# Gate weights in both partition halves for the spreads, and other orders of work in attention

**Profile.** One profiled execution on the slowest core, in us unless ns is written; L12 is line 12 of the kernel. 1 busy time (PEld: TensorE's weight loads), 2 busy tenths in 40 slices (PEclk: granted clock), 3 DMA queues, 4 the chain that ended last, 5 costly groups with the idle time before them and its releaser, 6 DMA issues.

```text
span 298.5 us, 6117 instructions
## 1 busy us (share of the span) xinstructions
PE 268.5 (90%) x2509; PEld 126.3 (42%) x2509; DVE 192.3 (64%) x361; ACT 190.6 (64%) x222; POOL 125.8 (42%) x89
## 2 busy tenths in 40 slices
PE   0899999998778698897989999999999999999975
PEld 0754425255454465564766323323233323242425
DVE  2274587957898687777879658677752665291153
ACT  1123716479666877779986886777677567667610
POOL 1003420786998683983912223530732022340330
PEclk9999999999999999999999999999999999999995
DMA  7999992001000100000000000001000000001001
GB/s 169 273 338 347 252 166 42 18 11 30 0 2 1 37 2 0 2 2 3 2 2 2 0 3 0 0 2 36 2 0 0 25 13 0 2 3 35 0 2 35
DMA packets 18263, 13.90 MB, mean 47 GB/s; under 512 B 7836, under 2 KB 17438, under 8 KB 18236
## 3 DMA queue, kind: packets, MB, share of 16 engines
q1 hardware_dynamic: 13588, 9.06, 13.0%
q10 hardware_dynamic: 4648, 4.46, 5.4%
HBM read 11.68 MB, written 1.05 MB: 43 GB/s over the span
## 4 chain that ended last, share of the span: by engine, by line
PE 65%; ACT 9%; DVE 7%; POOL 6%; DMA 5%; issue 5%; SPq 2%; POOLq 0%; DVEq 0%; ACTq 0%
PE ps L1811 19%; PE ps L1791 10%; PE ps L1793 5%; DMA xs<-x_dram 5%; PE ps L1582 5%; PE ps L1386 4%; POOL xs L1324 4%; PE ps L1601 3%; PE ps L1821 3%; ACT xs L633 3%; ACT xs L650 3%; PE ps L1553 2%; DVE mpart L948 1%; PE ps L1608 1%; PE ps L1416 1%
## 5 line engine op out<-in xcount | busy, mean ns | idle before, releaser
L1324 POOL TENSOR_TENSOR xs<-xs 128x1024 f16<-128x1024 f32 x24 | 52.8, 2214 | 19.4 <-ACT xs L650 19.2
L1356 POOL TENSOR_TENSOR xs<-xs 128x1024 f32<-128x1024 f32 x11 | 26.1, 2369 | 52.4 <-DVE xs L1166 52.4
L708 ACT ACTIVATE xs<-ps,b_sb 128x1024 f32<-128x1024 f32 x32 | 33.9, 1110 | 17.1 <-PE ps L1794 17.1
L1166 DVE TENSOR_TENSOR xs<-ps,xs 128x512 f32<-128x512 f32 x30 | 19.3, 684 | 30.6 <-PE ps L1811 22.2
L633 ACT ACTIVATE xs<-ps 128x1024 f16<-128x1024 f32 x32 | 33.4, 1042 | 8.1 <-PE ps L1582 7.8
L948 DVE TENSOR_REDUCE mpart<-ps 128x1 f32<-128x512 f32 x48 | 31.3, 689 | 6.8 <-PE ps L1553 6.8
L1791 PE MATMUL ps<-FA,WA 128*128 128x512 f16 x128 | 33.3, 381 | 1.9 <-ACT xs L650 1.5
L1386 PE MATMUL ps<-xs,G 128*64 128x512 f32 (+1 forms) x160 | 32.9, 542 | 1.2 <-DVE G L773 0.9
L650 ACT ACTIVATE xs<-ps 128x1024 f32<-128x1024 f32 x32 | 33.3, 1041 | 0.8 <-POOL xs L1324 0.8
L1811 PE MATMUL ps<-xs,w_sb 128*64 128x512 f32 x128 | 30.8, 603 | 0.5 <-DVE xs L1166 0.5
L1331 POOL TENSOR_TENSOR csum<-euler,csum 128x8 f32<-128x8 f32 (+1 forms) x5 | 7.6, 1529 | 39.1 <-DVE csum L1034 39.1
(11 more groups left out here) (234 smaller groups left out, 549.1 us busy)
## 6 DMA issues: line engine op xcount, KB each, us to landing
xs<-x_dram ACTq DMA_DIRECT2D x3, 1024.0 KB, 16.6
xs<-x_dram SPq DMA_DIRECT2D x3, 1024.0 KB, 19.0
w1f<-w_dram SPq DMA_DIRECT2D x2, 512.0 KB, 16.2
out_dram<-h_tok SPq DMA_DIRECT2D x3, 256.0 KB
wf_sb<-wf_dram SPq DMA_DIRECT2D x1, 630.0 KB
xs<-x_dram SPq DMA_DIRECT2D x1, 576.0 KB, 9.2
xs<-x_dram ACTq DMA_DIRECT2D x1, 576.0 KB, 10.6
KA<-ktab_dram SPq DMA_DIRECT2D x4, 128.0 KB, 12.0
```

Of the source, the lines that this page charges most:

```text
L708: nc.scalar.activation(hid(x), banks(2 * (x % 2), 2), ACT.Gelu, bias=b1_sb[:, n:n + 1], scale=1.0 / WSCALE).then_inc(gelu_done, 1)
L1324: nc.gpsimd.tensor_tensor(Plo[:, t % PART_RING, :], P32[:, t % P_RING, :], Phi[:, t % PART_RING, :], ALU.subtract).then_inc(plo_done, 1)
L1356: nc.gpsimd.tensor_tensor(esum, esum, eterm, ALU.add).then_inc(sum_ready, 1)
```

**Starting point.**

| | us |
|---|---|
| median of 3 runs | 300.49 |
| lowest and highest run | 300.41, 300.78 |
| profiled execution, its own time | 300.31 |
| span of the profile | 298.5 |
| TensorE busy in the span | 268.5 (90%) |
| VectorE busy | 192.3 (64%) |
| ScalarE busy | 190.6 (64%) |
| GpSimd busy | 125.8 (42%) |

**Computes.**

```python
scores = softmax(Q @ K.T / 8 + sum_n beta[n] * cos(2 * pi * |i - j| / T_n))
h = h + scores @ V
top_w, top_i = top_k(norm(h) @ Wg + bg, 2)
w = sum(one_hot(top_i) * softmax(top_w)[..., None])
for e in range(8):
    out = out + w[:, e:e+1] * (gelu(xf @ W1[e] + b1[e]) @ W2[e] + b2[e])
h = h + out
```

**Patch.** The tile of the gate weights holds the first 512 tokens of a batch in partitions 0 to 63 and the last 512 in 64 to 127. The selection matrix and the expert biases have a copy for each half. A spread's two products, one for each 512 tokens, read 64 rows each, from different halves. The transposed weights are made in two column halves of one PSUM bank, and ScalarE copies 128 x 512 instead of 64 x 1024.

```diff
         wT = w1f[:, :].bitcast(F16)
-        b2f = sb("b2f", [128, D])
-        B2A = sb("B2A", [128, D], F16)
-        B2B = sb("B2B", [128, D], F16)
+        b2f = sb("b2f", [128, 2, D])
+        B2A = sb("B2A", [128, 2, D], F16)
+        B2B = sb("B2B", [128, 2, D], F16)
         sel_sb = sb("sel_sb", [128, E // 2, 128], F16)
...
 
-        def wT_count(c):
-            return SEQ if c < B else B
-
-        def wT_cols(c):
-            return slice(c * SEQ, c * SEQ + wT_count(c))
+        def weights_of(c):
+
+            return wT[:, 512 * c:512 * c + 512] if c < B else wT[0:64, 512 * B:512 * B + B]
+
+        def weights_of_tile(c, i):
+            return wT[:, 512 * c + 128 * (i % 4):512 * c + 128 * (i % 4) + 128]
 
...
             for g in range(2):
-                sp.dma_start(b2f[32 * g:32 * g + E, :], b2).then_inc(b2_landed, 16)
-            sp.dma_start(sel_sb[:, :, :], sel.rearrange("p (a m) -> p a m", m=128)).then_inc(ffn_w_landed, 16)
+                for h in range(2):
+                    sp.dma_start(b2f[64 * h + 32 * g:64 * h + 32 * g + E, h, :], b2).then_inc(b2_landed, 16)
+            for g in range(2):
+                sp.dma_start(sel_sb[64 * g:64 * g + 64, :, :], sel[0:64].rearrange("p (a m) -> p a m", m=128)).then_inc(ffn_w_landed, 16)
             for g in range(2):
...
             def take_weights(c):
-                act.wait_ge(wT_cleared, 2)
+                act.wait_ge(w1_lo, 4)
                 act.wait_ge(wT_done, c + 1)
-                nc.scalar.activation(wT[0:64, wT_cols(c)], banks(6, 2)[0:64, 0:wT_count(c)], ACT.Copy).then_inc(wT_copied, 1)
+                nc.scalar.activation(weights_of(c), ps[:, 6, :] if c < B else ps[0:64, 6, 0:B], ACT.Copy).then_inc(wT_copied, 1)
 
...
                 pe.wait_ge(w_ready, 2 * c + 2)
-                for i in range(tile_count(c)):
-                    last = nc.tensor.matmul(banks(6, 2)[0:64, 128 * i:128 * i + 128],
-                                            wcur[:, c * TILES + i, :, :].rearrange("p g e -> p (g e)"), ident16[:, :], start=True, stop=True)
+                for j in range(4 if c < B else 1):
+                    for h in range(2 if c < B else 1):
+                        last = nc.tensor.matmul(ps[64 * h:64 * h + 64, 6, 128 * j:128 * j + 128],
+                                                wcur[:, c * TILES + 4 * h + j, :, :].rearrange("p g e -> p (g e)"), ident16[:, :], start=True, stop=True)
                 last.then_inc(wT_done, 1)
...
                 for k in range(2):
-                    last = nc.tensor.matmul(ps[:, 6 + k, :], sel_sb[:, p, :], wT[:, cols(b, 512 * k, 512)], start=True, stop=True)
+                    rows = slice(64 * k, 64 * k + 64)
+                    last = nc.tensor.matmul(ps[:, 6 + k, :], sel_sb[rows, p, :], weights_of(b)[rows, :], start=True, stop=True)
                 last.then_inc(spread_done, 1)
...
                         nc.tensor.matmul(to, esum[:, 128 * i:128 * i + 128], fold[:, :], start=True, stop=False)
-                    nc.tensor.matmul(to, wT[:, cols(b, 128 * i, 128)], B2A[:, :], start=False, stop=False)
-                    last = nc.tensor.matmul(to, wT[:, cols(b, 128 * i, 128)], B2B[:, :], start=False, stop=True)
+                    nc.tensor.matmul(to, weights_of_tile(b, i), B2A[:, i // 4, :], start=False, stop=False)
+                    last = nc.tensor.matmul(to, weights_of_tile(b, i), B2B[:, i // 4, :], start=False, stop=True)
                 last.then_inc(fold_done, 1)
 
             def beside_first(u):

```

```diff
-
-            def clear_transposed(k):
-
-                pool.wait_ge(w1_lo, 4)
-                pool.wait_ge(plo_done, 5 + 2 * k)
-                nc.gpsimd.memset(wT[64:128, 2050 * k:2050 * k + 2050], 0.0).then_inc(wT_cleared, 1)
-                pool.wait_ge(wT_cleared, k + 1)
-
-
...
             first_rstd(3)
-            low_parts(0, 3, 4)
-            clear_weights()
-            low_parts(0, 4, 5)
-            clear_transposed(0)
-            low_parts(0, 5, 7)
-            clear_transposed(1)
-            low_parts(0, 7, TILES)
+            pool.wait_ge(n1_scaled, B)
+            low_parts(0, 3, TILES)
             for b in range(1, B - 1):
                 low_parts(b, 0, TILES)
-            low_parts(B - 1, 0, 3)
+            clear_weights()
+            low_parts(B - 1, 0, 1)
+            pool.wait_ge(ln_centred, N2 + 1)
+            low_parts(B - 1, 1, 3)
             rstd(N2, 128, TILES)
...
                     tile_maxima(b + 2, 0, 1)
+                if b < B - 2:
+                    low_parts(b, TILES - 1, TILES)
                 split_class_key(b + 1)
-                low_parts(b, TILES - 1, TILES)
+                if b == B - 2:
+                    low_parts(b, TILES - 1, TILES)
 
```

```diff
 
-                sp.wait_ge(q_hi, b + 2)
+                sp.wait_ge(q_hi, b + 2 + (b == B - 1))
                 sp.dma_start(QA[0:64, part], QB[0:64, part]).then_inc(hi_moved[b - 1], 16)
-                sp.wait_ge(k_hi, b + 2)
+                sp.wait_ge(k_hi, b + 2 + (b == B - 1))
                 sp.dma_start(KA[0:64, part], KB[64:128, part]).then_inc(hi_moved[b - 1], 16)
...
                 project_keys_hi(k, cols, n)
+
+            def last_columns(h):
+                return slice((B - 1) * SEQ + 512 * h, (B - 1) * SEQ + 512 * h + 512)
+
+            def project_last_hi(h):
+
+                act.wait_ge(qk_done, B + 1 + h)
+                nc.scalar.activation(QB[0:64, last_columns(h)], ps[0:64, 6 + h, :], ACT.Copy, scale=QSCALE / WSCALE).then_inc(q_hi, 1)
+                nc.scalar.activation(KB[64:128, last_columns(h)], ps[64:128, 6 + h, :], ACT.Copy, scale=1 / WSCALE).then_inc(k_hi, 1)
 
...
                         split_high(B - 1)
-                    elif b == 1 and t == 1:
-                        project_queries_hi(B, batch_cols(B - 1), SEQ)
                     elif b == B - 1 and t == 3:
...
                     elif b == 1 and t == 1:
-                        project_keys_hi(B, batch_cols(B - 1), SEQ)
+                        project_last_hi(0)
+                        project_last_hi(1)
                     if t == TILES - 2 and b < B - 1:
...
 
+            def project_last_low(h):
+
+                cols = slice((B - 1) * SEQ + 512 * h, (B - 1) * SEQ + 512 * h + 512)
+                dve.wait_ge(q_hi, B + 1 + h)
+                nc.vector.scalar_tensor_tensor(QB[64:128, cols], ps[0:64, 6 + h, :], QSCALE / WSCALE, QB[0:64, cols],
+                                               ALU.mult, ALU.subtract).then_inc(q_lo, 1)
+                dve.wait_ge(k_hi, B + 1 + h)
+                nc.vector.scalar_tensor_tensor(KB[0:64, cols], ps[64:128, 6 + h, :], 1 / WSCALE, KB[64:128, cols],
+                                               ALU.mult, ALU.subtract).then_inc(k_lo, 1)
+
             def third_values_hi():
...
                 if b == 1:
-                    project_low(4, slice(3 * SEQ, 4 * SEQ), SEQ)
+                    project_last_low(0)
+                    project_last_low(1)
                 tile_maxima(b + 1, 1, 2)
...
                     last = nc.tensor.matmul(to, bias16[:, 0:2 * D], ones16[:, 0:m], start=False, stop=True)
-                last.then_inc(qk_done, 1)
+                    if k == B:
+                        last.then_inc(qk_done, 1)
+                if k < B:
+                    last.then_inc(qk_done, 1)
 
```

```diff
                             project_queries_keys(B, SEQ)
+                            values_high(b, 0)
                         elif b == B - 1:
                             class_rows()
                         scores(b, 3)
-                    values_high(b, t)
+                    if not (b == 1 and t == 0):
+                        values_high(b, t)
+                    if b == 1 and t == 1:
+                        values_low(b, 0)
                     if t == KEY_AT[b]:
...
                         if b and t == 1:
-                            if b == 1:
-                                pe.wait_ge(q_lo, B + 1)
-                                pe.wait_ge(k_lo, B + 1)
                             for h in halves:
+                                if b == 1:
+                                    pe.wait_ge(q_lo, B + 1 + h % 2)
+                                    pe.wait_ge(k_lo, B + 1 + h % 2)
                                 tile_turn(b + 1, h)
...
                         gate(0)
-                    if t > 0:
+                    if t > 0 and not (b == 1 and t == 1):
                         values_low(b, t - 1)
```

More of the change, by code:

```diff
@@ L268, in build @@
         wcur_cleared = sem("wcur_cleared")
-        wT_cleared = sem("wT_cleared")
         b2_cleared = sem("b2_cleared")
@@ L593, in split_weights @@
             def split_weights():
-                act.wait_ge(ffn_w_landed, 80)
+                act.wait_ge(ffn_w_landed, 96)
                 nc.scalar.activation(WA[:, :], w1f[:, 0:E * H], ACT.Copy, scale=WSCALE).then_inc(w1_hi, 1)
@@ L598, in split_weights @@
```

(12 more changed lines are left out.)

**Forecast.** The prediction took GpSimd to bound attention's first batch and TensorE the experts. Its terms, 3.0 + 1.0 + 3.5 + 0.8 = 8.3 us off 300.5 us, gave 292.2 us, within 288.5 to 296.5 us.

**Outcome.** The edit saved 2.9% of the run time.

The changed kernel takes 292.13 us (median of 4 executions, 291.49 to 293.62), the kernel before 300.45 us (300.37 to 300.78). The ratio is 0.9711, with a 95% interval of 0.968 to 0.9743.

The account below looks back on a forecast made before the run.

Parts of the forecast that it names:

- The limits: TensorE sets the pace of the experts (busy 31.51 of 32.00 us), GpSimd that of attention's first batch (24.52 of 26.00 us).
- The first batch of attention: Two GpSimd memsets disappear, one moves behind the third batch: GpSimd gains 5.46 us less its new wait, counted as 3.0 us.
- The halved last projections: With earlier value products, they shorten the ring of waits at the second batch's start by about 1 us.
- A spread: In the experts, two 64-row products in opposite halves start together, freeing 0.22 us each; sixteen give 3.5 us.
- nearly all: Nearly all of the sixteen spreads' 3.5 us lies on the path, because TensorE is the limit in the experts.
- The transposed weights: Made in two column halves, with a shorter copy of them, they add about 0.8 us.

**Why the prediction was right, and where its terms were not.**

The forecast of 292.2 us met the measured 292.13 us, but partly by luck: terms that were off cancelled.

**The limits.** It took TensorE for the limit in the experts and GpSimd for that in the first batch of attention. Both hold: TensorE was busy for 128.20 of 130.56 us in the experts, and with the three clears put back into the changed kernel the time rose from 292.0 to 297.7 us.

**The first batch of attention: 3.0 us forecast.** From the first exponential to that of the second batch's second tile the time fell by 2.64 us (28.08 to 25.44). The term's size was nearly right, its account was not. It counted the gain as the 5.46 us of the three memsets, cut to what TensorE's own work allows, and took the new wait on the normalised tokens for a cost. In the traces neither piece gains anything there alone, though each of the two has a fall of TensorE's clock of its own in it. With the wait taken out of the changed kernel, VectorE's multiply took 2.60 instead of 0.69 us, since a low part on GpSimd had started 0.07 us ahead of it, and the stretch took 28.77 us, 0.69 us more than before (the clock was 0.79 from 80 to 88 us). The kernel took 294.0 us instead of 292.0. With the clears put back and the wait kept it took 30.43 us, 2.35 us more than before (0.72 from 88 to 94 us). Moved to an idle place in the kernel before, the clears brought 2.0 us of its 300.7.

**The halved last projections: 1.0 us forecast.** This step did not arrive in the time, though its mechanism did. With whole projections, and the value products in the old order, the changed kernel took 291.83 us, against 292.02 us with halves: no difference that can be measured. From the second batch's second tile to the third batch the halves took 20.36 us where TensorE kept a granted clock of 1.00 (in the changed kernel with spreads over 128 rows, and 20.35 us without the new wait), against 21.44 us with whole projections: 1.08 us less. But in both profiles of the changed kernel itself the clock fell to 0.72 from 97 to 103 us, which made it 21.94 us. That this stretch is still 0.83 us shorter than before (22.77 us), near the forecast, is luck. The 1.33 us from 22.77 to 21.44 us have another source. In the kernel before, VectorE's cast for the class key lasted as long as the memset beside it, its low part came behind the cast, and TensorE waited for the low part:

```profile
91.22 1.81 DVE L967 CAST ckey<-ckey 128x16 f16<-128x16 f32 x1
93.15 1.22 DVE L1055 TENSOR_TENSOR xs<-xs 128x1024 f16<-128x1024 f32 x1
94.43 0.42 PE L1608 MATMUL ps<-Vh,xs 128*128 128x65 f16 x8 [1.33 <-DVE xs L1055]
```

In the changed kernel the memset is gone from there, the low part goes ahead of the cast, and this wait has vanished. No run takes that order back alone.

**A spread: 0.22 us forecast, sixteen of them 3.5 us.** The mechanism is right: the two 64-row products that spread the gate weights run side by side. Two sizes were off. A spread frees more, 0.33 us between the hidden pair before it and the output product behind it (0.85 to 0.52 us), because it also starts 0.21 us behind that pair and not 0.31 us. In the kernel before, the spread's weight loads stand at 168.91 us, 0.31 us behind the start of the pair at 168.60 us; now they stand at 165.10 us, where the pair starts. In the section "The mechanism" of "TensorE: Matmul & The Clock Gate" the Trainium skill says that a weight load is pulled ahead of products in flight where its row group does not conflict with theirs, or where it goes to the background weight buffer. The trace has one load that ran ahead and one that did not, though the pair fills both halves of the rows in either kernel, so row groups alone do not tell the two apart. In these rows about 0.10 us stands where consecutive products change their shape (0.31 us, against 0.21 to 0.22 us from one 64-row pair to the next): between a 64-row pair and a 128-row spread, and between a spread of either kind and the output products. With 64-row spreads the first of these is gone.

And not "nearly all" of it arrives. With spreads over 128 rows TensorE was busy for 4.50 us more, and the experts lasted only 2.87 us longer. In the first batch of experts TensorE now waits for the gate weights of the second, which VectorE makes:

```profile
177.25 2.35 POOL L1369 TENSOR_TENSOR xs<-xs 128x1024 f32<-128x1024 f32 x1 [4.91 <-DVE xs L1190]
177.62 2.07 DVE L1045 TENSOR_TENSOR chosen<-logits,top 128x64 f32<-128x64 f32 x1
...
184.79 2.35 POOL L1369 TENSOR_TENSOR xs<-xs 128x1024 f32<-128x1024 f32 x1
184.86 2.37 DVE L1060 SCALAR_TENSOR_TENSOR expd<-rank,csum 128x64 f32<-128x64 f32 x1 [0.18 <-POOL csum L1346]
...
188.45 0.22 DVE L1069 TENSOR_TENSOR xs<-weights,xs 128x64 f16<-128x64 f32 x1
188.82 0.41 PE L1733 MATMUL ps<-ident,xs 128*64 128x128 f16 x8 [1.14 <-DVE xs L1069]
```

Two operations on 64 elements a partition, whose neighbours take 0.23 us, take 2.07 and 2.37 us beside an addition on GpSimd. The kernel before had such holds too, and a shorter wait:

```profile
181.78 1.75 DVE L1025 TENSOR_TENSOR chosen<-logits,top 128x64 f32<-128x64 f32 x1
189.00 2.35 DVE L1042 SCALAR_TENSOR_TENSOR chosen<-rank,expd 128x64 f32<-128x64 f32 x1
192.69 0.55 PE L1712 MATMUL ps<-ident,xs 128*64 128x128 f16 x7 [0.27 <-DVE xs L1049]
```

So the holds are not new. VectorE's work from the gate's logits to the split weights lasts 11.56 us and lasted 11.28 us before, while TensorE comes to this place sooner with its shorter spreads, and waits there for 1.14 us. With spreads over 128 rows in the changed kernel it waited for 0.26 us. The 0.88 us between the two are half of what did not arrive (4.50 less 2.87 us).

**The transposed weights: 0.8 us forecast.** What the experts gained without the side-by-side products is 0.96 us (130.56 to 129.60 us). On TensorE a set of eight such products now takes 0.33 us to the next product (163.57 to 163.90 us) and took 0.54 us before (166.86 to 167.40 us).

**Not forecast:** 0.58 us from the last output products to the end, where the granted clock was 0.75 before and 0.80 after in the profiled executions.

**The main cause**, then, is two causes of similar size. GpSimd no longer clears weights among the low parts of the first batch and lets VectorE go first once (2.6 us, the two together, neither alone); and the spreads use both halves of the rows at once (2.9 us), with shorter transposes beside them (1.0 us, by subtraction). The 0.8 us in the rest of the second batch are what is left of the new orders of work after a fall of the clock. GpSimd's second new wait, in the last batch, was not taken out by itself; from the last tile of the second batch to the experts the time is the same (40.69 and 40.68 us).

**What to carry to other kernels.**

Before work is taken from an engine that is busy all the time, look at what else it holds up: the same operation with two durations (0.69 and 2.60 us) names a lock, and a short wait on the engine that holds it can be worth more than it costs. In these runs it was worth something only with the clears gone: with them still among the low parts and the same wait, the stretch to the second batch's second tile took 30.43 us, against 28.08 us in the kernel before. Two products that use half of the rows each should read from opposite halves; here the pair took 0.31 us to the next product, where two products over all rows took 0.54 us, and laying data out for it can make clearing work vanish as well. Count what arrives at the end and not what the engine saves: of 4.50 us taken from an engine that was busy for 98% of the time, 2.87 us arrived.

**What the hardware showed beyond that.**

A shorter kernel can lose its clock. In both profiles of the changed kernel TensorE's granted clock fell to 0.72 from 97 to 103 us, and this cost 1.58 us against kernels with the same code there and a clock of 1.00. TensorE had been busy for 1.76 of the 3.00 us ahead of the fall in the first of these profiles, with its longest waits 1.07 and 0.45 us. The same two waits stand in the changed kernel with spreads over 128 rows and in the one without the new wait, and there the clock stayed at 1.00; the kernel before waited for 2.02 us at this place and kept 1.00 as well. What decides is open. A gain of 1.08 us from shorter waits can so be lost in the same stretch.

A short VectorE operation can last as long as a memset on GpSimd beside it. In the kernel before, a cast of 128 x 16 elements started 0.02 us behind a memset of 1.80 us and took 1.81 us; in the changed kernel it takes 0.17 us.
